# Window attention with a depthwise convolution: tokens kept on partitions, transposes by DMA, projection in the next image's rows

## The diff under test

The results of attention and of the convolution both stay with tokens on partitions, and are added there. The probabilities and the finished sum are split into f16 halves first and transposed by DMA (`dma_start_transpose`); the block-diagonal copies of k and P and their DMAs go. Scores and their product with v are matmuls of 64 x 64, on the quarters of the array (96 + 96 a row, where 48 + 48 of 128 x 64 and 8 transposes were). The projection of image i-1's row r, and the addition to x, are done in row r of image i; the last image's come at the end. Softmax works on a whole row in one instruction where it took two halves. Loads and stores go by rows of windows (runs of 224 bytes). The tokens of a row of windows lie in another order in the last addition and the normalisation (`in_image_order`). Half the convolution's banks go through ScalarE and are added by GpSimd, half are added by VectorE.

```diff
-        CONVB = (SB, VB, QKB, SB, VB, OB, SB, QKB)
+        CONVB = (VB, VB + 1, SB, SB + 1, QKB, QKB + 1, VB, SB, OB, OB + 1, QKB, VB + 1, SB + 1, QKB + 1, VB, SB)
+        FIRST, SECOND = 4, 8
+        BY_ACT = (0, 2, 4, 6, 8, 10, 12, 14)
...
+        O = sb("O", [P, N1, N2, CP])
+        Pn = sb("Pn", [P, 2, HEADS, T])
+        ph = sb("ph", [P, 2, HEADS, 2, DH], F16)
+        PT = sb("PT", [P, 2, 2, HEADS, P], F16)
+        tmp = sb("tmp", [P, 2, BANK])
...
         def pixels(t, r):
-            v = t.rearrange("p (a i b j) -> p i j a b", a=WS, i=N1, b=WS, j=N2)
-            return v[:, r]
+            return t.rearrange("p (a i b j) -> p i a b j", a=WS, i=N1, b=WS, j=N2)[:, r]
+        def in_image_order(t):
+            return t.rearrange("p (j a b) -> p a b j", a=WS, b=WS)
...
+        def xc_by_dve(i, r):
+            return r == 0 or (i + 1 == B and r % 2 == 0)
...
+            def turn_p(g):
+                sp.wait_ge(p_hi, g + 1)
+                sp.wait_ge(p_lo, g + 1)
+                if g >= 2:
+                    sp.wait_ge(pv_done, g - 1)
+                sp.dma_start_transpose(PT[:, g % 2].rearrange("p u g q -> p (u g) q"),
+                                       ph[:].rearrange("p u g e k -> p (u g e k)")).then_inc(p_turned[g % 2], 16)
+            def turn_xc(i, r):
...
+                for u in range(2):
+                    sp.dma_start_transpose(xc_t(r)[:, u], xc(u, r)).then_inc(xc_turned[r % 2], 16)
+            def store(i, r):
+                sp.wait_ge(res_done, 2 * (i * N1 + r + 1))
+                for kc in range(KC):
+                    sp.dma_start(rows_of(out_v[i][:, kc], r, r + 1),
+                                 rows_of(xb[:, i % 2, kc], r, r + 1)).then_inc(stored[r], 16)
+            def load(i, r):
...
             for i in range(B):
+                for r in range(N1):
+                    g = i * N1 + r
+                    if i and r == 0:
+                        turn_xc(i - 1, 0)
+                        turn_xc(i - 1, 1)
+                    if i and r:
+                        store(i - 1, r - 1)
+                    if i and r >= 2 and i + 1 < B:
+                        load(i + 1, r - 2)
+                    if i >= 2 and r < 2:
+                        load(i, N1 - 2 + r)
+                    if i and 0 < r < N1 - 1:
+                        turn_xc(i - 1, r + 1)
+                    if r:
+                        turn_p(g - 1)
...
+            def add_conv(i, n):
+                m = i * NA + BY_ACT.index(n)
+                pool.wait_ge(conv_act, m + 1)
+                pool.wait_ge(o_read, 2 * N1 * (i + 1))
+                to = conv_bank(n)[1]
+                nc.gpsimd.tensor_tensor(to, tmp[:, m % 2].rearrange("p (w c) -> p w c", c=CB), to,
+                                        ALU.add).then_inc(conv_pool, 1)
...
+            def scores(g):
+                pe.wait_ge(qk_lo, 4 * (g + 1))
+                if g:
+                    pe.wait_ge(s_read, g)
+                for p in range(PAIRS):
+                    for ob in range(KC):
+                        for n, (u, v) in enumerate(PASSES):
+                            for e in range(2):
+                                for w in range(2):
+                                    t, at = (2 * p + w) * T, (p * KC + ob) * T
+                                    m = nc.tensor.matmul(ps[DH * w:DH * (w + 1), SB + e, at:at + T],
+                                                         q[DH * e:DH * (e + 1), u, ob, t:t + DH],
+                                                         k[DH * e:DH * (e + 1), v, ob, t:t + T],
+                                                         start=(n == 0), stop=(n == NP - 1))
...
+            def attend(i, r):
...
+                for half in range(2):
+                    for jj in range(WB):
                         for ob in range(KC):
+                            for n, (u, v) in enumerate(PASSES):
+                                for e in range(2):
+                                    b = half ^ e
+                                    j = b * WB + jj
+                                    x, y = divmod(r * N2 + j, YW)
+                                    m = nc.tensor.matmul(
+                                        ps[DH * e:DH * (e + 1), OB + b, jj * CP + ob * DH:jj * CP + (ob + 1) * DH],
+                                        PT[DH * e:DH * (e + 1), g % 2, u, j // 2 * KC + ob, DH * (j % 2):DH * (j % 2 + 1)],
+                                        vq[DH * e:DH * (e + 1), v, x, ob * DH:(ob + 1) * DH, y],
+                                        start=(n == 0), stop=(n == NP - 1))
...
             for i in range(B):
                 ahead = i + 1 < B
+                if i:
+                    conv_is_read(i - 1)
+                    scores(i * N1)
+                    project_v(i, 0, 0)
+                    project_v(i, 0, 1)
+                    project_qk(i, 1, (0, 1))
+                    project_out(i - 1, 0, OB)
+                for r in range(1, N1):
+                    if r > 1:
+                        project_qk(i, r, (0, 1))
+                    project_v(i, r, 0)
+                    if taps_first(i, r) is not None:
+                        build_taps(taps_first(i, r), r)
+                    project_qk(i, r, (2, 3))
+                    project_v(i, r, 1)
...
+                    if r >= 2:
                         attend(i, r - 2)
...
+                    if i:
+                        project_out(i - 1, r, OB if r < 2 else QKB)
+                    if r < N1 - 1:
+                        scores(i * N1 + r)
+                if ahead:
+                    project_qk(i + 1, 0, (0, 1))
+                attend(i, N1 - 2)
+                convolve(i, range(FIRST))
+                if ahead:
+                    project_qk(i + 1, 0, (2, 3))
+                convolve(i, range(FIRST, SECOND))
                 attend(i, N1 - 1)
+                convolve(i, range(SECOND, BANKS))
+            conv_is_read(B - 1)
+            for r in range(N1):
+                project_out(B - 1, r, (OB, QKB)[r % 2])
...
+            def v_high(i, r, b):
+                g = i * N1 + r
+                if i:
+                    act.wait_ge(xc_turned[r % 2], 32 * ((g - N1) // 2 + 1))
+                act.wait_ge(v_done, 2 * g + b + 1)
+                nc.scalar.mul(*v_parts(0, r, b), 1.0 / UP).then_inc(v_hi, 1)
```

More of the change, by code:

```diff
@@ L166, in window_attention_block @@
         x_second = sem("x_second_rows_loaded")
-        x_loaded = sem("x_loaded")
-        stored = sem("stored")
+        x_third = sem("x_last_rows_loaded")
+        x_image = sem("x_second_image_loaded")
+        x_row = [sem(f"x_row{r}_loaded") for r in range(N1)]
+        stored = [sem(f"row{r}_stored") for r in range(N1)]
         xf_ready = sem("xf_ready")
@@ L185, in window_attention_block @@
         p_ready = sem("p_ready")
[L186 to L189, removed]
+        p_hi = sem("p_hi")
+        p_lo = sem("p_lo")
+        p_turned = [sem(f"p_transposed{n}") for n in range(2)]
         pv_done = sem("pv_done")
@@ L281, in tap_part, with tap_bank @@
+        def tap_bank(g):
+            return QKB if g and g % 2 == 0 else OB
         def tap_part(g, u, e):
             n = min(WB, T - g * WB)
[L284 to L293, removed]
@@ L296, in window_attention_block, with taps_first, taps_second @@
[L296 to L301, removed]
+            return (tap_cols[DH * e:DH * e + T, u, :, DH * e + g * WB:DH * e + g * WB + n],
+                    ps[DH * e:DH * e + T, tap_bank(g) + u, 0:n * P].rearrange("p (k c) -> p c k", k=n))
+        def taps_first(i, r):
+            return 2 * r - 1 if i == 0 and 0 < r < N1 - 1 else None
+        def taps_second(i, r):
+            return 2 * r if i == 0 and 0 < r < N1 - 1 else None
@@ L303, in window_attention_block, with xc_dve_count, xc_pool_count @@
+        def xc_by_dve(i, r):
+            return r == 0 or (i + 1 == B and r % 2 == 0)
+        def xc_dve_count(i, r):
+            return sum(xc_by_dve(a, b) for a in range(i + 1) for b in range(N1) if (a, b) <= (i, r))
+        def xc_pool_count(i, r):
+            return i * N1 + r + 1 - xc_dve_count(i, r)
         block = ctx.enter_context(nc.Block())
@@ L363, in _ @@
[L363 to L366, removed]
-                    sp.dma_start(rows_of(out_v[last][:, kc], lo, hi),
-                                 rows_of(xb[:, last % 2, kc], lo, hi)).then_inc(stored, 16)
-            sp.wait_ge(stored, (last * PIECES + KC * (len(cuts) - 1)) * 16)
+            for kc in range(KC):
+                sp.dma_start(rows_of(xb[:, 0, kc], 4, N1), rows_of(x_v[0][:, kc], 4, N1)).then_inc(x_third, 16)
@@ L372, in _ @@
+            last = B - 1
+            turn_xc(last, 0)
+            turn_xc(last, 1)
+            for r in range(N1):
+                if r + 2 < N1:
+                    turn_xc(last, r + 2)
+                store(last, r)
+            for r in range(N1):
+                sp.wait_ge(stored[r], 16 * KC * B)
         @block.gpsimd
```

(281 more changed lines are left out.)

628 lines of the change are left out of this document (158 added, 470 removed).

## The computation

```python
x = (x - bn_mean) * bn_gamma / sqrt(bn_var + EPS) + bn_beta     # x: 32 x 256 x 56 x 56
xw = windows(x)                       # 64 windows an image, each 7 x 7 = 49 tokens of 256 channels
q, k = split(einsum('oc,bchw->bohw', w_qk, xw))                 # 4 heads of 64 channels
v = einsum('oc,bchw->bohw', w_v, xw)
attn = softmax(einsum('bnqd,bnkd->bnqk', q, k) / 8)             # 49 x 49 for each window and head
x_spa = einsum('bnqk,bnkd->bnqd', attn, v)
xc = x_spa * attn_w + depthwise7(v) * c7 + depthwise5(v) * c5 + depthwise3(v) * c3 + v
return shortcut + einsum('oc,bchw->bohw', w_proj, image(xc))    # the convolutions stay inside a window
```

## Baseline

| what | value |
|---|---|
| time, median of 3 runs | 581.42 us (580.87 to 585.67) |
| span of the profiled execution, slowest core | 579.9 us (all cores 576.7 to 579.9) |
| TensorE busy (matmul) | 515.5 us, 89%, 9557 matmuls |
| VectorE, ScalarE, GpSimd busy | 404.2 us (70%), 338.0 us (58%), 209.2 us (36%) |
| granted TensorE clock, slowest core | 0.987 of full |
| DMA queue of the kernel | 52.5 MB, 34% of 16 engines' span |
| TensorE, transposes of P, of the convolution (busy) | 38.4 us, 34.9 us |
| scaling of P by GpSimd, 392 elements | 866 ns each, 64 of them |
| chain that ended last | PE 49%, DVE 27%, ACT 8%, DMA 5%, POOL 4% |

### One profiled run, no edit

One profiled execution on the slowest core, in us unless ns is written; L12 is line 12 of the kernel. 1 busy time (PEld: TensorE's weight loads), 2 busy tenths in 40 slices (PEclk: granted clock), 3 DMA queues, 4 the chain that ended last, 5 costly groups with the idle time before them and its releaser, 6 DMA issues.

```text
span 579.8 us, 21190 instructions; the slowest of 8 cores (576.7 to 579.9 us)
## 1 busy us (share of the span) xinstructions
PE 513.6 (89%) x9557; PEld 394.3 (68%) x9557; DVE 404.5 (70%) x731; ACT 337.8 (58%) x593; POOL 209.2 (36%) x195
## 2 busy tenths in 40 slices
PE   0888888887998989998998999999998999998895
PEld 0566666665975767676975677677875767776862
DVE  8777666664589657765489666766489766764595
ACT  1768888885543666765443666765352666753431
POOL 9333333333055333543055333453054333431031
PEclk9989999999999999999999999999999999999998
DMA  7352465222000777433000577434000572223007
GB/s 182 64 141 58 95 165 134 58 58 58 5 1 1 208 209 192 121 94 78 3 1 1 177 219 199 136 70 100 4 3 0 172 209 71 58 65 80 2 1 222
DMA packets 44041, 53.88 MB, mean 93 GB/s; under 512 B 5680, under 2 KB 37424, under 8 KB 43952
## 3 DMA queue, kind: packets, MB, share of 16 engines
q1 hardware_dynamic: 43952, 52.53, 34.0%
HBM read 13.99 MB, written 12.85 MB: 46 GB/s over the span
## 4 chain that ended last, share of the span: by engine, by line
PE 48%; DVE 27%; ACT 9%; DMA 6%; POOL 4%; issue 3%; SPq 3%; POOLq 0%; DVEq 0%; ACTq 0%
PE ps L481 14%; PE ps L499 11%; DMA PT<-pt 6%; PE ps L579 6%; DVE xb L962 6%; PE ps L620 5%; PE ps L540 4%; POOL Pn L413 4%; PE ps L517 3%; DVE Pn L914 3%; DVE mx L912 3%; ACT xf L713 3%; DVE O L947 3%; PE ps L555 3%; PE ps L598 2%
## 5 line engine op out<-in xcount | busy, mean ns | idle before, releaser
L481 PE MATMUL ps<-xn,wqk 128*128 128x392 f16 x768 | 143.5, 335 | 0.6 <-DVE k L871 0.3
L413 POOL TENSOR_TENSOR Pn<-Pn,rs 128x392 f32<-128x392 f32 x64 | 55.3, 866 | 228.0 <-DVE rs L923 228.0
L481 PEld LDWEIGHTS ps<-xn,wqk 128*128 128x128 f16 x768 | 70.2, 97 | 54.4 <-issue 3.5
L499 PE MATMUL ps<-wv,xn 128*64 128x128 f16 x3072 | 98.0, 220 | 2.2 <-issue 2.2
L499 PEld LDWEIGHTS ps<-wv,xn 128*64 128x64 f16 x3072 | 88.0, 110 | 14.8 <-issue 13.7
L421 POOL TENSOR_TENSOR xc<-O,xc 128x392 f16<-128x392 f32 x47 | 43.2, 933 | 118.2 <-ACT xc L767 118.2
L620 PE MATMUL ps<-xc,wp 128*128 128x392 f16 x384 | 70.2, 333 | 5.8 <-DVE xb L962 5.5
L713 ACT ACTIVATE xf<-xb,bna 128x392 f32<-128x392 f32 x64 | 69.4, 1093 | 9.0 <-DVE bna L867 8.8
L733 ACT ACTIVATE vc<-ps 128x512 f16<-128x512 f32 x64 | 38.3, 599 | 52.1 <-PE ps L499 43.7
L555 PE MATMUL ps<-PT,vc 128*64 128x98 f16 x1536 | 53.1, 224 | 9.5 <-DMA PT<-pt 6.9
L555 PEld LDWEIGHTS ps<-PT,vc 128*64 128x64 f16 x1536 | 49.7, 154 | 13.4 <-DMA PT<-pt 8.1
(11 more groups left out here) (73 smaller groups left out, 712.9 us busy)
## 6 DMA issues: line engine op xcount, KB each, us to landing
kd<-k SPq DMA_DIRECT2D x64, 196.0 KB, 3.4
PT<-pt SPq DMA_DIRECT2D x64, 196.0 KB, 3.7
xb<-in_x SPq DMA_DIRECT2D x24, 392.0 KB, 6.6
out_x<-xb SPq DMA_DIRECT2D x24, 392.0 KB, 4.9
out_x<-xb SPq DMA_DIRECT2D x2, 980.0 KB, 5.9
xb<-in_x SPq DMA_DIRECT2D x2, 784.0 KB, 8.3
xb<-in_x SPq DMA_DIRECT2D x2, 588.0 KB, 7.3
out_x<-xb SPq DMA_DIRECT2D x2, 588.0 KB, 4.5
```

The costliest lines, as they stand in the source:

```text
L413: nc.gpsimd.tensor_tensor(Pw[:, b], Pw[:, b], rs[:, b].unsqueeze(2).broadcast_to([P, N2, T]), ALU.mult).then_inc(p_ready, 1)
L481: m = nc.tensor.matmul(tokens(ps[:, QKB + g % 2, 0:ROW]), wqk[:, u, kc, h * P:(h + 1) * P], xn[:, v, r % 2, kc, :, 0:T], start=(n == 0 and ...
L499: m = nc.tensor.matmul(ps[DH * e:DH * (e + 1), VB + b, j % WB * CP:(j % WB + 1) * CP], xn[:, u, r % 2, kc, j], wv[:, v, kc, e], start=(n = ...
```

## Timing with the edit

New time over old: 1.104, so slower.

The changed kernel takes 643.2 us (median of 4 runs, 640.7 to 646.3) beside 581.8 us: 1.104 times as long, 95% interval 1.099 to 1.109. The profiled execution has a span of 640.4 us, 60.5 more than the 579.9 of before. In some executions the cores of one die or both show a lower granted clock and the time is longer; ratios and intervals leave such runs out.

A forecast was written before the change was run, and what follows sets the result against it. TensorE was taken to bound the kernel almost everywhere. At 120.8 us an image, 9.6 less, four images give 38 us back and the last projection costs 12: 581.4 - 38 + 12 = 555 us, 525 to 592 in 8 of 10 cases.

The forecast's parts named there:

- the convolution: In each image: 11.5 us for its 384 matmuls, carried over from the kernel before (8.61 us for 288).
- Waits at the end of an image: End of each image's convolution: about 5.5 us, where GpSimd adds eight banks one after the other.
- The last image's projection: After the last image: it stands alone behind transposing DMAs, priced at 12 us more.
- a row with the projection in it: In each image's rows: 4.30 + 2.92 + 2.15 = 9.37 us plus small matmuls, 12.97 us a row.
- The small matmuls: In each row: 192 matmuls for scores and their product with the values, estimated at 3.6 us.
- The rival forecast: In rows: quarter matmuls don't overlap, 30 ns each, 5.8 us a row, about 623 us; slower by over 1%: 0.20.
- The doubt about the DMA queue: In rows: four loads or stores (such a load took 4.4 us) and two transposes come near the row's 13 us.

## Looking back

### Why the prediction was wrong

**The main cause.** The changed kernel interleaves eight channel pairs of the convolution in a PSUM bank, so that each matmul writes its 64 results 32 bytes apart. Such a matmul takes 57 ns, where one that writes into a single stretch of 64 words takes 30. Put alone into the kernel before, this write made it 616.9 us instead of 583.2 (1.057 times, interval 1.053 to 1.062): 34 us by itself, more than half of the 61 us that the change lost. Taken out of the changed kernel it brought back only about 14 us (1.080 times before instead of 1.104), because GpSimd's eight serial additions then ended the image; with these cut to an eighth too, which leaves part of the sum out, another 12 (1.028 instead of 1.049, both with the end of the last image put in better order), while cut alone in the changed kernel they brought nothing (1.101 against 1.104). The second cause is the end of the last image, where its projection stands alone: 27 us longer than before.

**The step that failed.** The forecast took the convolution over from the kernel before at 11.5 us an image and gave no reason why its price should stay. It takes 23.5: over four images 48 of the 88 us between the forecast of 555 and the measured 643.2. The number of matmuls, the shapes of their operands and their columns are indeed the same; what changed is the pattern of their output, and the forecast had priced the matmul by its inputs.

The page "TensorE: Matmul & The Clock Gate" of the Trainium skill, section "Wait — 56ns, not 53.3ns?", puts matmuls that follow each other at full clock at columns / 2.4 GHz plus about 2.5 ns, an estimate of 29 ns for 64 columns. The traces agree for results side by side (30 and 31 ns), not for results 32 bytes apart (57 ns at a granted clock of 1.00); there the measurement decides.

**Two smaller terms, of the right kind and too small.** Neither was worked out from a row. Waits at the end of an image were put at 5.5 us; 8.9 were seen in the second image (1.20 + 2.25 + 1.39 + 0.90 + 3.13), among them one for the transposing DMA of the last row's probabilities and one for that of the sum; the images beside it had 6.5 and 6.4. The last image's projection was priced at 12 us more; it takes 27 more from the last convolution matmul to the end (60.4 against 33.3). About half of that is the order of the work (14 us by the traces): each row's low half (the low f16 part of its sum) waited behind the addition to x of the row before, and its DMA behind that row's stores. With the low halves and the DMAs put first the end took 46 us, and on top of the repaired convolution that order was worth 18 us (1.049 instead of 1.080). What is left there is mostly the issuing queue: 22 us for 16 transposing DMAs and 17 us for the stores behind them.

**What was right.** TensorE bounds the rows, and taking both kinds of transposes off it worked: a row with the projection in it takes 13.23 us where 12.97 were forecast. The small matmuls took 3.86 us a row for the forecast 3.6, though the two halves differ: scores run at 9 ns a matmul, the product with the values at 31. The rival forecast, that the quarters of the array would not overlap at all and so cost 5.8 us a row, holds for the product alone; its 623 us lies nearer to the measured 643.2 than the forecast does, but that is luck, as the row it rests on took 13.23 us and not its 15.2. The doubt about the DMA queue didn't come true in the rows, though a row has three transposing DMAs and not the two that it counted: rows kept their 13.23 us with loads, stores and transposes in flight, and the 4.4 us that TensorE waited in all for the transposed probabilities lie at the ends of the four images.

With the measured terms of the second image the sum nearly closes. Eight rows of 13.23 (105.8), 23.5 of convolution and 8.9 of waits make 138.2 us an image, 7.8 more than the 130.4 before; four images are 31 us, and with 27 at the end that makes 640 us; 643.2 were measured.

**What stays open.** With the convolution and the end repaired and the additions cut short the kernel still took 1.028 times the time before, 16 us more. In its trace the last convolution matmul ends at 548.3 us (546.7 before) and 47.8 us follow (33.3 before). So nearly all that is left lies behind the last convolution, and up to there the change has gained nothing either: rows and ends of images together took as long as before. Whether the last image's projection can be had for less wasn't tried further. The convolution's write was tried only within one stretch and 32 bytes apart, so which distance begins to cost is open.

### What to carry to other kernels

When a stage is "not touched", compare the access pattern of its output too: a layout chosen for the reader can double the price of the matmul that writes it. Price a chain at the end of a stage as a chain, with each hand-over, and expect that repairing its longest link shows the next one: here the first repair of a stage gave 14 us, and the second, worth nothing alone, gave 12 behind it. Work moved into the next iteration leaves the last iteration's share standing alone, in the order in which the queues were written.

### What the hardware showed that was not expected

- A 128 x 128 matmul of 64 columns takes 30 ns when its f32 results fill a stretch of 64 words of PSUM and 57 ns when they stand 32 bytes apart, at the same granted clock of 1.00, in two kernels with different weights' pitch. In the kernel before, the stretch is filled in runs of two words that jump within it, and that cost nothing beside writing it in order (30 and 31 ns).
- Matmuls of 64 x 64 that cycle through all four quarters of the array, with 49 columns, took 9 ns each; those that alternate between two quarters on the diagonal, with 64 columns read 8 bytes apart, took 31 ns each. The page "TensorE: Matmul & The Clock Gate" of the Trainium skill, section "The mechanism", has matmuls on different tiles of the array overlap; the scores agree with that, the product's 31 ns doesn't show it. Which difference between the two decides wasn't tried.
- After a wait of 2.25 us at the end of an image the granted clock fell from 1.00 (2.4 GHz) to 0.50 (1.2 GHz) during the next matmuls, and it rose to 1.00 again while the convolution's matmuls ran without a gap. With the convolution's results side by side, the projection after a wait of 2.94 us took 3.85 us at a mean of 0.54; in the rows one takes 2.15 at 1.00.
- A transposing DMA of 256 KB lands 4.2 us after its issue, one of 512 KB 4.9 us (medians), and the queue needs 1.3 us to issue one of the former.
- GpSimd's addition of 512 elements took 1275 ns with its input in order and 1542 ns with a stride of 64 elements.
